# Products of zeros for TensorE in four stages of a graph network kernel

**Trace summary.** The page is one execution under the profiler, slowest core; times in us unless marked ns, Lnnn a source line. Parts: engine busy times, 40 slices in busy tenths (PEclk is TensorE's granted clock), DMA queues, the critical chain, the costliest instruction groups (busy, mean ns, idle before and its releaser), DMA issues. The chain is left out here.

```text
span 6553.1 us, 95544 instructions
## 1 busy us (share of the span) xinstructions
PE 4442.2 (68%) x24436; PEld 3413.6 (52%) x24436; DVE 3159.0 (48%) x10862; ACT 2407.2 (37%) x5319; POOL 2274.4 (35%) x2356
## 2 busy tenths in 40 slices
PE   4157777778776776767775555678766888897332
PEld 1035555556566665655553553356565666676332
DVE  1035555455533556777865553222333444444644
ACT  3136556444423554444453444322100433343000
POOL 3757777000001444344610000377400133301777
PEclk9999999888878998988787666676756988898555
DMA  1011444233343333343421224422233433345443
GB/s 41 1 42 45 114 120 124 90 112 108 106 106 90 92 93 92 102 111 107 122 68 41 69 61 107 115 61 59 69 107 108 133 117 110 114 130 122 77 70 55
DMA packets 772000, 591.54 MB, mean 90 GB/s; under 512 B 585635, under 2 KB 710866, under 8 KB 771752
## 3 DMA queue, kind: packets, MB, share of 16 engines
q1 hardware_dynamic: 696616, 495.29, 26.3%
q0 software_dynamic: 75264, 95.01, 7.2%
HBM read 326.13 MB, written 265.75 MB: 90 GB/s over the span
## 5 line engine op out<-in xcount | busy, mean ns | idle before, releaser
L330 POOL DMA_INDIRECT ringG<-T,stg x980 | 950.0, 969 | 3359.4 <-DVE stg L339 3062.7
L466 PE MATMUL ps<-Wd,ringG 128*96 128x128 f32 x2352 | 534.9, 342 | 777.8 <-issue 244.6
L466 PEld LDWEIGHTS ps<-Wd,ringG 128*96 128x96 f32 x2352 | 404.7, 211 | 855.6 <-issue 787.2
L369 DVE TENSOR_TENSOR_SCAN zT<-keepT,zT,ps 96x512 f32<-96x512 f32 x343 | 436.3, 1272 | 582.1 <-PE ps L468 356.4
L1282 PE MATMUL ps<-cent,wx 96*125 96x128 f32 (+1 forms) x2016 | 446.1, 306 | 83.1 <-DVE wh L1360 83.1
L1267 PE MATMUL ps<-wx,W 96*96 96x500 f32 (+1 forms) x504 | 265.3, 643 | 258.2 <-DMA wx<-in_xT 197.0
L1283 PE MATMUL ps<-W3C,wh 97*125 97x128 f32 (+1 forms) x2016 | 433.2, 300 | 0.0
L1282 PEld LDWEIGHTS ps<-cent,wx 96*125 96x125 f32 (+1 forms) x2016 | 350.6, 217 | 147.7 <-DVE wh L1360 147.7
L515 ACT ACTIVATE sdv<-mv,epsc 128x4 f32<-128x4 f32 x196 | 58.3, 297 | 966.6 <-DVE mv L405 964.5
L1369 DVE TENSOR_TENSOR wq<-wq,wc 125x384 f32<-125x384 f32 (+1 forms) x252 | 131.6, 557 | 545.4 <-ACT wq L1332 545.4
L1553 DVE TENSOR_REDUCE dss<-wq 125x4 f32<-125x384 f32 (+1 forms) x252 | 139.4, 553 | 518.3 <-ACT wq L1536 518.3
(11 more groups left out here) (326 smaller groups left out, 10460.7 us busy)
## 6 DMA issues: line engine op xcount, KB each, us to landing
ringS<-T SPq DMA_DIRECT2D x294, 192.0 KB
T<-ringO SPq DMA_DIRECT2D x245, 192.0 KB, 2.2
wx<-in_xT SPq DMA_DIRECT2D x200, 187.5 KB
X2T<-w SPq DMA_DIRECT2D x200, 187.5 KB, 2.6
w<-X2T SPq DMA_DIRECT2D x200, 187.5 KB
out_x<-wc SPq DMA_DIRECT2D x200, 187.5 KB
T<-ringS SPq DMA_DIRECT2D x104, 192.0 KB
T<-wc SPq DMA_DIRECT2D x104, 192.0 KB, 1.9
```

Source lines behind the costliest of these rows:

```text
L330: pool.indirect_dma_start(ring[:, j, t, :], None, table, bass.IndirectOffsetOnAxis(ap=stg[:, k, TG * j + t:TG * j + t + 1], axis=0)).then_ ...
L369: dve.tensor_tensor_scan(zT[0:D, b], keepT[0:D, ds(g * GW, GW)], ps[0:D, ZB + b], last, ALU.mult, ALU.add).then_inc(S("z"), 1)
L466: ins = pe.matmul(o, ringG[:, j, t], Wd[:, b, t], start=True, stop=not p["own"])
```

**Starting point.**

- time, median of 3: 6536.49 us
- time of the profiled execution: 6555.07 us
- its span: 6553.1 us
- mean granted TensorE clock: 0.813
- busy: TensorE, VectorE, ScalarE, GpSimd: 4442.2, 3159.0, 2407.2, 2274.4 us
- TensorE busy, 3850 to 3900 us (attention sum): 26.92 us, clock 0.64
- TensorE busy, 4400 to 4450 us (message): 39.08 us, clock 0.76
- TensorE busy, 4850 to 4900 us (joining): 33.04 us, clock 0.57
- TensorE busy, 6450 to 6500 us (last hop): 18.50 us, clock 0.50

**Task.**

```python
x = _layernorm(x + gcn3(x, edge_index, W1, b1, W2, b2, W3, b3))      # three hops of A @ (h @ W) + b
h = x @ W                                                            # attention
e = leaky_relu(a_src[src] + a_dst[dst], 0.2)
e = jnp.exp(e - segment_max(e, dst)[dst])
alpha = e / (segment_sum(e, dst)[dst] + 1e-16)
x = _layernorm(x + jnp.tanh(segment_sum(h[src] * alpha[:, None], dst) + bias))
node = _mlp(x, W_node, ...)                                          # _mlp: relu, then batch norm
message = _mlp(concat([x[row], x[col], _mlp(edge_attr, W_edge, ...)]), W_msg, ...)
x = _layernorm(x + segment_sum(message, col) + node)
neigh1 = segment_sum(x[src], dst) * inv_deg[:, None]                 # two mean hops
neigh2 = segment_sum(neigh1[src], dst) * inv_deg[:, None]
x = _layernorm(x + 0.5 * neigh1 + 0.5 * neigh2)
```

**Patch.** A helper `spin` multiplies the identity by 512 columns of zeros into a bank of PSUM that these stages do not read. It is issued twice between the segment sum and the row product of each group of the attention sum and of the last hop, once at the end of each group of the message stage, and twice after the signal of each group of the joining stage: 98, 98, 49 and 98 products.

```diff
+        def spin(times):
+
+            for _ in range(times):
+                nc.tensor.matmul(ps[:, DB + 3, 0:GW], ident[:], zero[:, 0:GW], start=True, stop=True)
...
                 def group(j):
                     if j + 1 < NJ:
                         seg(i, j + 1)
+                    if p["tail"] in ("tanh", "half"):
+                        spin(2)
                     rows_(i, j)
...
                     if j + 1 < NJ:
                         turned(i, j + 1)
                     seg(i, j)
+                    spin(1)
...
                         ins = pe.matmul(o, (wc, wq)[j % 2][0:D + 2, 2 * GW + t * P:2 * GW + (t + 1) * P], AM[:],
                                         start=False, stop=True)
                     ins.then_inc(S("cv"), 1)
+                    spin(2)
```

**Effect.** Run time went up by 0.65%.

The changed kernel takes 6603.72 us (median of 5, 6586.46 to 6607.42) against 6557.45 us for the kernel before, run beside it (median of 5): a ratio of 1.0065, 95% interval 1.0045 to 1.0085. That is slower, by 43 us by the ratio and 46.3 us by the two medians. The profiled execution took 6586.46 us, its span is 6584.5 us, and the mean granted clock of TensorE rose from 0.813 to 0.851.

What follows compares the result with a forecast made beforehand. Three of four stages were taken to wait on something other than TensorE, the attention sum to be a serial loop of TensorE and ScalarE. 6536.5 + 70 - 20 + 8 gave about 6594 us, range 6515 to 6650.

Steps and rivals of the forecast that it cites:

- The sum of the attention stage: Attention sum: two products of zeros per group lie on the serial TensorE-ScalarE loop, adding 70 us over 49 groups.
- the cold case: Attention sum: a group whose burst starts cold, at half clock, grows by about 2 us.
- near even split of cold and warm groups: Attention sum: half the 49 groups grow about 2 us, half come out even; with some cold bias, +70 us.
- a way to a faster kernel: Full clock held through gaps: attention sum loses about 15 us, joining about 60, kernel about 6465; faster by over 0.5%: 0.17.
- 8 us together: Message stage and last hop: GpSimd's requests set the pace, zeros fall into slack; 8 us added for fills and tail.
- 20 us back: Joining stage: zeros fall into waits for loads and a warm clock nearly halves real products, saving 20 us.
- the three terms: Attention sum +70 us, joining stage -20 us, message stage and last hop together +8 us.

**Why the prediction was right.**

**The main cause: filler (products whose result nobody reads) on a serial loop.** The kernel became 43 to 46 us slower because two products of zeros per group of the attention sum stand between the segment sum and the row product, on a loop in which TensorE and ScalarE wait for each other. With those products alone the kernel was slower by a ratio of 1.0106 (1.0077 to 1.0135) and the stage took 487.9 us instead of 431.8; with the same products moved behind the rows the stage took 374.5 us and the kernel was 1% faster (0.9901, 0.9878 to 0.9925). The products and their count are the same, and only the place differs.

**The sum of the attention stage.** The prediction said that a group whose burst of products starts at half clock would grow by about 2 us, and that one kept at full clock would come out even. An even split over 49 groups gives +49 us; it leaned to the cold case and took +70 us. Measured: +55.6 us. The chain of waits shows the loop untouched:

```profile
ACT L511 <- PE ps L479: 158.3, 28, 5.8
PE ps L466 <- ACT Dg L498: 142.2, 35, 4.9
...
L466 PE MATMUL ps<-Wd,ringG 128*96 128x128 f32 x376 | 116.5, 411 | 199.7 <-ACT Dg L498 142.2 <-DVE Wd L358 57.5
L479 PE MATMUL ps<-WG,zT 97*128 97x128 f32 x385 | 74.7, 358 | 0.5 <-DVE zT L369 0.3
```

before, and after the change

```profile
ACT L518 <- PE ps L484: 193.2, 28, 7.8
PE ps L471 <- ACT Dg L505: 142.2, 35, 4.9
...
L471 PE MATMUL ps<-Wd,ringG 128*96 128x128 f32 x376 | 111.3, 394 | 191.2 <-ACT Dg L505 142.2 <-DVE Wd L363 49.0
L185 PE MATMUL ps<-zero,ident 128*128 128x512 f32 x192 | 105.9, 679 | 0.0
L484 PE MATMUL ps<-WG,zT 97*128 97x128 f32 x384 | 50.7, 275 | 0.0
```

(waits first: total us, times, longest; then groups of TensorE by line: count, busy us, mean ns of a record, idle time before). TensorE waits for ScalarE's diagonal 142.2 us in both, to the tenth, so whatever TensorE's burst gains in length the loop gains. TensorE is busy 293.92 us after and 228.24 before: the bursts gained 105.9 us of zeros and lost about 40.2 us of real products (records overlap at their ends, so this split is rough and only their difference is exact); the wait for VectorE's diagonal fell from 57.5 to 49.0 us. 105.9 - 40.2 - 8.5 = 57.2 us, close to the 55.6 measured.

**Where the warm clock came and where it did not.** The full clock arrived late in the burst: the rows, behind the zeros, went from 358 to 275 ns a record, the segment sum, ahead of them, only from 411 to 394. In 35 of the 49 groups the segment sum waits for a diagonal. Its first two records took 0.71 us, half clock, in 32 of them before, in 21 after the change, and in 3 with the products behind the rows; in nearly all the others they took 0.43 us. After the change the 14 that did not begin at half clock still took 2.7 to 3.3 us, against 3.2 to 3.5 for the 21: the clock fell while they ran (in one of them two records took 0.38 us early and 0.63 us late). With the zeros inside the gap 23 of the 35 took 1.8 us, the mean record of the segment sum was 324 ns, and the stage's mean clock was 0.87 instead of 0.79. So the forecast's near even split of cold and warm groups held; at its own 2 us for each of 60% of the groups the sum would have been 59 us, and its lean to the cold case was too strong. The growth of cold and warm groups was not measured apart. The forecast also named a way to a faster kernel, full clock held through the gaps of the attention sum and of the joining stage. In the attention sum that did not happen; in the joining stage the clock rose and the time hardly followed. The Trainium skill, page "TensorE: Matmul & The Clock Gate", section "HAM oscillation — how this bites in real kernels", describes a loop that waits between bursts and begins each one throttled; the trace before agrees, with the 4.91 us wait and 32 of 35 segment sums begun at half clock. Its section "Loop structure matters more than you think" says that the loop nest decides whether matmuls stay warm; here the nest is the same and the order of two calls inside it already moves the stage's clock, 0.79 against 0.87.

**Message stage and last hop.** Both were said to be paced by GpSimd's indirect requests, with the zeros falling into slack, and were given 8 us together. They changed by 0.6 us and 1.0 us, both shorter, though the clock rose from 0.71 to 0.79 and from 0.54 to 0.69. GpSimd was busy 368.36 and 368.10 us of 495 in the one, 355.36 and 355.16 us of 480 in the other, and nearly all its idle time between requests was its own issue. The products were free there and the clock was worth nothing there. The 8 us were too much.

**Joining stage.** It was given 20 us back: a warm clock was to shorten the real products, and the zeros were to fall into the time that TensorE waits for loads. Its first product of a group, by buffer, before and then after:

```profile
L985 PE MATMUL ps<-cent,wc 96*128 96x128 f32 x224 | 63.6, 379 | 80.8 <-DMA wc<-AGG 43.4 <-DMA wc<-LINE 37.4
L985 PE MATMUL ps<-cent,wq 96*128 96x128 f32 x168 | 48.8, 387 | 46.4 <-DMA wq<-AGG 28.1 <-DMA wq<-LINE 18.3
...
L993 PE MATMUL ps<-cent,wc 96*128 96x128 f32 x224 | 51.7, 318 | 58.1 <-DMA wc<-AGG 33.2 <-DMA wc<-LINE 24.8
L993 PE MATMUL ps<-cent,wq 96*128 96x128 f32 x168 | 38.1, 312 | 26.4 <-DMA wq<-AGG 20.1 <-DMA wq<-LINE 6.3
```

The clock did rise, from 0.64 to 0.85, and TensorE's real products fell from 218.73 to about 254.44 - 96.0 = 158.4 us (the zeros took 96.0). But the stage was only 7.7 us shorter in the whole change and 2.6 us with the three stages changed alone, and without any products of zeros it took from 332.8 to 338.7 us in four traces: the gain is not clear of that. The term was mis-sized. TensorE's waits for loads fell from 127.2 to 84.4 us, so 43 of the 96 us of zeros went into the wait, and the other 53 took most of the 60 us that the real products gave back. Whether fewer products would have left more, or the loads set the pace anyway, no run took apart; a load stands in SyncE's order behind stores, and these wait for VectorE's rows 179.6 us before and 178.0 after. Without the attention sum's products the changed kernel is level with the one before (1.0003, 0.9986 to 1.0019).

**The total.** 70 - 20 + 8 = +58 us was forecast, and 46.3 us of stage differences measured; the errors of the three terms, -14.4, +12.3 and -9.6 us, partly cancel. That the forecast time, 6594 us, came within 10 us of the measured 6603.72 is in part luck: it started from 6536.49 us, and the kernel before took 6557.45 us beside the changed one. Those 21 us more cover the 12 us by which the effect was set too high.

**What to carry to other kernels.**

Filler that is to keep TensorE's clock up belongs where TensorE waits, behind the last result that another engine is waiting for, and here two products fitted into that wait (no run tried more there); ahead of such a result every product lengthens the loop. Before adding it, ask whether the stage waits for TensorE at all: a higher clock in a stage paced by GpSimd's requests brought nothing, and in one where TensorE waits for loads nothing clear of the scatter. Read a stage's length from the first and last start of one of its own lines, since the rest of the kernel moved by as much as the effect, and compare it over several traces: a stage that was not changed moved by 6 us.

**What the runs showed that was not expected.**

- The same 98 products of zeros cost 55.6 us ahead of the rows and saved 57.3 us behind them: a swing of 113 us, 1.7% of the kernel, from the order of two calls.
- Added products are cheaper than the first ones: with two a group 107.2 / 98 = 1.09 us each, and with four a group 0.77 us for each of the added two, in one trace each. The first ones run partly at half clock, which may be the reason; no run took that apart.
- The part of the kernel ahead of the attention sum, the same in all six kernels, varied by 40 us: its first tanh starts between 3570.9 and 3611.1 us. It starts 13 us later in the trace with the attention sum's products alone than in that of the whole change. This may be part of why the whole change (6603.72 us) came out below the kernel with those products alone (6627.65 us), though the stage is equally long in both; the rest of that gap was not taken apart.
